# A recurrent row kernel without its matmuls on zeros in rows 1 to 13

## The chip, the core and the metric

The kernel runs on one core of a Trainium2 chip. The metric is the device time of one execution in microseconds (us). The kernel before takes 361.38 us (median of 3 runs, 361.12 to 361.85).

## What is computed

The input `x` is 32 images of 64 channels and 16 x 16 pixels. Two residual blocks follow each other:

```
x = x + (conv3x3(layernorm over channels(x)) + bias) * layer_factor
t = x as 32 sequences of 256 tokens of 64 channels
t = t + recurrence(layernorm over channels(t))
recurrence, per token:   i = sigmoid(x U_i + b_i + h V_i)
                         g = tanh   (x U_c + b_c + h V_c)
                         o = sigmoid(x U_o + b_o + h V_o)
                         c = h * c + i * g ;   h = o * tanh(c)
```

The convolution's weights are gathered from a hashed pool. Everything is 32-bit. The recurrence has 256 steps that can only run one after the other, and each needs h of the step before.

## The kernel before

The 32 images lie as two halves of 16 on the 128 partitions (64 channels each). The work goes by image row: 16 rows (r = 0 to 15) of 16 pixels (w = 0 to 15), and each pixel is one step of the recurrence for all images at once. While row r's 16 steps run, the other work of the following rows is done between them: layer norm and convolution (taps) for row r+2, second layer norm and the projections x U + b for row r+1.

Every engine has its own instruction stream, written out by hand; a stream runs strictly in its order, and semaphores connect the streams. One step goes round as follows. TensorE (`step`, L498 to L510) waits for h of the step before, and then does 24 small matmuls (8 for each of the gates i, g, o, tiles of 64 x 32 with 16 columns, all recorded at L506). ScalarE does the sigmoid of i (L754), the tanh of g (L756) and the sigmoid of o (L758). VectorE makes the new c with a scan (L939), ScalarE its tanh (L762), and VectorE the new h (`hist`, L948) and h * c (L951).

After each step TensorE's stream has side work, set by the number w in `row` (L580 to L655):

- w = 0: `center_x` of row r+2. w = 1: taps. w = 2: `var_x`, one tap. w = 3: taps. w = 4: `spread_rstd_x`. w = 5, 6 and 7: taps of row r+1 (their last).
- w = 8: `center_t` of row r+1, first half, which waits for VectorE's `tok` (L917). w = 9: `var_t` and `center_t` of the second half. w = 10: taps of row r+2. w = 11: `spread_rstd_t`, `var_t`, one tap.
- w = 12 to 15: the biases, the projections for row r+1 (L489) and one `spread_rstd_t`.

Beside these stand matmuls whose two operands are a tile of zeros (`fill`, L512 to L517): 128 x 128 weights in bf16, 256 columns, written to halves of PSUM banks that nobody reads at the time. `fill_free(halves)` does two of them for each unit, into the g bank of the next row; `fill(n)` does n into the convolution's bank. In rows 2 to 13 they stand after the steps w = 0 (2 matmuls), 1 (2), 5 (2), 8 (4, ahead of `center_t`), 9 (2, ahead of `var_t`), 12 (2, ahead of the biases), 13 (1), 14 (2, ahead of a wait for VectorE's `tn`) and 15 (2): 19 for each row. Row 1 lacks those of w = 0, 1 and 5 and has 13. Row 0, which has a function of its own (`row_0`), has 4 after w = 11 and no others. In row 14 there is no row r+2 to prepare, and `fill_free` stands in for that work too. Row 15 has no side work but `fill(6)` after each step except the last, and the kernel begins with 54 matmuls on zeros before the first input has arrived.

Of the kernel before, what the change touches and what calls it, by code (L numbers as in the profile page):

```python
# [77 lines left out]
HALF_FILL = 2  # L78
# [8 lines left out]
def metaformer_block(nc, x, pool, conv_bias, layer_factor, u, v, b, out):  # L87

    ctx = ExitStack()
    with ctx:  # L90
# [4 lines left out]
        def ps(name, shape):  # L95
            return ctx.enter_context(nc.psum_tensor(name, shape, F32))
# [54 lines left out]
        g_ps = [ps(f"g_ps_{n}", [P, 2 * HTOK]) for n in range(2)]  # L151
# [209 lines left out]
        def _(pe):  # L361
            def center_x(k):

                if k in (0, HEAD):
                    pe.wait_ge(x_head_in if k < HEAD else x_tail_in, 16 * X_DMAS)
                if k > 1:
                    pe.wait_ge(xn_done, HALVES * k)
                nc.tensor.matmul(
                    ln1_bank(k)[:, NEAR], center_mat[:],
                    x_sb[:, :, k : k + 1, :].rearrange("p b r w -> p b (r w)"), start=True, stop=True,  # L370
                ).then_inc(xc_ready, 1)

            def var_x(k):

                pe.wait_ge(sq1_ready, k + 1)
                if k > 1:
                    pe.wait_ge(xc_copied, k + 1)
                for n in range(N_TILES):
                    last = nc.tensor.matmul(
                        var1_cols(k)[:, 2 * n : 2 * n + 2], sq1[:, k % HEAD, n * P : (n + 1) * P], mean_cols[:],  # L380
                        start=True, stop=True,
                    )
                last.then_inc(var1_ready, 1)
# [11 lines left out]
            def spread_rstd_x(k):  # L395

                if k < 2:
                    pe.wait_ge(inverse1_ready, k + 1)
                else:
                    pe.wait_ge(rstd1_ready, k - 1)  # L400
                pe.wait_ge(xc_copied, k + 1)
                spread(ln1_bank(k), rstd1[:, k % 2], range(N_TILES)).then_inc(spread1_ready, 1)
# [29 lines left out]
            def taps(k, which):  # L432
                first = (TAPS_OF_1 if k == 1 else ALL_TAPS)[0]
                if which[0] == first:

                    pe.wait_ge(xn_done, HALVES * (k + 1))
                    pe.wait_ge(tok_done, 1 if k == 1 else HALVES * k)
                for tap, half in which:
                    dy, dx = divmod(tap, 3)
                    if (dy, dx, half) == (2, 0, 0):  # L440

                        pe.wait_ge(xn_done, HALVES * min(k + 2, HH))
                    if (k, tap, half) == (1, 0, 0):
                        pe.wait_ge(dve_taps_ready, 4)
                    images = slice(half * HB // 2, (half + 1) * HB // 2)
                    last = nc.tensor.matmul(  # L446
                        conv_ps.rearrange("p (b w) -> p b w", w=WW)[:, images], w_taps[:, tap, :],
                        xn[:, k + dy, images, dx : dx + WW],
                        start=(tap, half) == first, stop=(tap == TAPS - 1), skip_group_check=True,
                    )  # L450
                if which[-1] == (TAPS - 1, 1):
                    last.then_inc(conv_ready, 1)
# [33 lines left out]
            def project(k, gate, half):  # L486

                cols = tokens(half)
                last = nc.tensor.matmul(  # L489
                    z_of(gate, k % 2, cols), u_sb[:, gate, :], tn[:, cols], start=False, stop=True,  # L490
                    skip_group_check=True,
                )
                if k == 0 and half == 0:
                    last.then_inc((zi_ready, zg_ready, zo_ready)[gate], 1)
                elif gate == O and half == 1:
                    last.then_inc(proj_done, 1)

            def step(r, parity, w):  # L498

                pe.wait_ge(h_ready, WW * r + w)  # L500
                slot = (parity * WW + w - 1) % (2 * WW)
                for gate, ready in ((I, zi_ready), (G, zg_ready), (O, zo_ready)):
                    z = z_of(gate, parity, slice(w * HB, (w + 1) * HB))
                    for q in range(0, P, COL_TILE):
                        rows = slice(q // C * C, (q // C + 1) * C)
                        last = nc.tensor.matmul(  # L506
                            z[q : q + COL_TILE], v_sb[rows, gate, q : q + COL_TILE],
                            hist[rows, slot, :], start=False, stop=True, skip_group_check=True,
                        )
                    last.then_inc(ready, 1)  # L510

            def fill(n, bank=conv_bank, start=False):  # L512

                for _ in range(n):
                    nc.tensor.matmul(  # L515
                        bank[:, FAR], fill_sb[:, 0:P], fill_sb[:], start=start, stop=True, skip_group_check=True
                    )  # L517
# [62 lines left out]
            def row(r, parity):  # L580
                other = 1 - parity
                k, more_x, more_taps = r + 2, r + 2 < HH, r + 2 < HH
                taps_at = TAPS_AT_ROW_1 if r == 1 else TAPS_AT

                def fill_free(halves):
                    fill(HALF_FILL * halves, g_ps[other], True)

                for w in range(WW):
                    step(r, parity, w)
                    if w == 0:  # L590
                        if more_x:
                            center_x(k)
                        else:
                            fill_free(2)
                        if r == 1:
                            pe.wait_ge(ig_ready, WW + 1)
                            project(1, I, 1)
                        else:
                            fill_free(1)
                    if w == 1 and r > 1:  # L600
                        fill_free(1)
                    if w == 2:
                        if more_x:
                            var_x(k)
                        else:
                            fill_free(2)
                    if w == 4:
                        if more_x:
                            spread_rstd_x(k)
                        else:  # L610
                            fill_free(3)
                    if w in taps_at:
                        taps(r + 1, taps_at[w])
                    if w == 1 and r == 1:
                        pe.wait_ge(ig_ready, WW + 2)
                        project(1, G, 1)
                        pe.wait_ge(o_ready, WW + 2)
                        project(1, O, 1)
                    if w == 5 and r > 1:
                        fill_free(1)  # L620
                    if w == 8:
                        fill_free(2)
                        center_t(r + 1, 0)
                    if w == 9:
                        fill_free(1)
                        var_t(r + 1, 0)
                        center_t(r + 1, 1)
                    if w == 11:
                        spread_rstd_t(r + 1, 0)
                        var_t(r + 1, 1)  # L630
                    if w in NEXT_TAPS_AT:
                        if more_taps:
                            taps(r + 2, NEXT_TAPS_AT[w])
                        else:
                            fill_free(len(NEXT_TAPS_AT[w]))
                    if w == 12:
                        fill_free(1)
                        bias(r + 1, G)
                        pe.wait_ge(tn_done, ln2_pass(r + 1, 0) + 1)
                        bias(r + 1, I)  # L640
                        project(r + 1, I, 0)
                    if w == 13:
                        project(r + 1, G, 0)
                        spread_rstd_t(r + 1, 1)
                        fill(1)
                    if w == 14:
                        fill(2)
                        pe.wait_ge(tn_done, ln2_pass(r + 1, 1) + 1)
                        bias(r + 1, O)
                        project(r + 1, O, 0)  # L650
                        project(r + 1, I, 1)
                    if w == 15:
                        project(r + 1, G, 1)
                        project(r + 1, O, 1)
                        fill(2)  # L655

            pe.wait_ge(fill_set, 1)
# [381 lines left out]
```

## Time and profile before

| | |
|---|---|
| median of 3 runs | 361.38 us |
| the profiled execution | 361.56 us |
| its span, first to last instruction | 359.8 us |
| recurrence, first to last new h (L948) | 21.2 to 355.7 us |
| PE busy | 328.1 us (91%), 7879 matmuls |
| VectorE, ScalarE, GpSimd busy | 51%, 48%, 18% |
| matmuls on zeros recorded (L515) | 439 |
| mean granted TensorE clock | 0.995 of full |

In the rows below, PE is TensorE's matmuls and PEld its weight loads, DVE is VectorE, ACT ScalarE, POOL GpSimd. Matmuls are pipelined, so that PE's busy time holds latencies as well as work. A 32-bit matmul is recorded as two. L506 means line 506 of the kernel. PEclk is the clock granted to TensorE as a share of full speed (1.00 is 2.4 GHz, 0.50 is 1.2 GHz).

### The profile page before, as it was taken

To read this page: it belongs to the slowest core of one execution; us is meant where nothing else is said; L and a number is where in the kernel's file an instruction comes from. 1 tells how busy PE (TensorE), PEld (TensorE's weight loads), DVE (VectorE), ACT (ScalarE), POOL (GpSimd) and SP (SyncE) were. 2 spreads that over 40 slices of the span, in tenths; PEclk is the share of its full clock that TensorE was granted. 3 is DMA by queue.
4 is the path that set the end of the run, shared out by engine and by line. 5 is a ranking of instruction groups with operands and counts; after the bars stand their busy time and mean duration, and the time that the engine had idled before them with its cause. 6 is when DMAs were issued, how large, how long until landed. Compare 5 with 4: busy or idle time off the path is not lost.

```text
span 359.8 us, 18676 instructions
## 1 busy us (share of the span) xinstructions
PE 328.1 (91%) x7879; PEld 252.9 (70%) x7879; DVE 182.5 (51%) x898; ACT 173.3 (48%) x1177; POOL 63.1 (18%) x86
## 2 busy tenths in 40 slices
PE   8999999999999999999999999999999999999883
PEld 6877777676777767677776767777676777766652
DVE  4555554454555445454544545454454545545442
ACT  1464544455544445554444555444454554445342
POOL 4010212212012221201222120122212012201000
PEclk9999999999999999999999999999999999999997
DMA  8720000100010000100001000100001000010101
GB/s 162 136 47 5 2 4 5 31 4 5 3 31 4 5 5 2 34 2 5 5 2 33 5 3 4 31 5 4 2 5 34 2 4 5 3 33 5 16 5 16
DMA packets 25994, 6.36 MB, mean 18 GB/s; under 512 B 23638, under 2 KB 25734, under 8 KB 25910
## 3 DMA queue, kind: packets, MB, share of 16 engines
q1 hardware_dynamic: 21398, 4.45, 6.8%
q10 hardware_dynamic: 4320, 0.66, 1.3%
q8 instruction: 62, 1.02, 1.2%
q14 instruction: 22, 0.18, 0.2%
q0 software_dynamic: 192, 0.05, 0.1%
HBM read 3.07 MB, written 2.82 MB: 16 GB/s over the span
## 4 chain that ended last, share of the span: by engine, by line
PE 38%; ACT 26%; DVE 25%; issue 8%; DMA 2%; POOL 0%
PE i_ps L506 19%; DVE cell_ps L939 14%; DVE hist L948 11%; ACT ih L754 11%; ACT cell_ps L762 10%; PE conv_ps L446 5%; ACT cell_ps L756 5%; PE o_ps L388 2%; DMA x_sb<-in_x 2%; PE g_ps L489 2%; PE i_ps L388 2%; PE o_ps L468 1%; PE g_ps L506 1%; PE o_ps L506 1%; PE conv_ps L515 1%
## 5 line engine op out<-in xcount | busy, mean ns | idle before, releaser
L939 DVE TENSOR_TENSOR_SCAN cell_ps<-cell_ps,ih 128x32 f32<-128x32 f32 x256 | 59.3, 232 | 93.7 <-ACT cell_ps L756 90.7
L754 ACT ACTIVATE ih<-i_ps 128x16 f32<-128x16 f32 x256 | 47.5, 185 | 116.3 <-PE i_ps L506 116.0
L506 PEld LDWEIGHTS i_ps<-hist,v_sb 64*32 64x32 f32 x2040 | 39.4, 104 | 76.0 <-DVE hist L948 72.1
L446 PE MATMUL conv_ps<-xn,w_taps 128*128 128x128 f32 x540 | 90.6, 293 | 0.4
L506 PE MATMUL i_ps<-hist,v_sb 64*32 64x16 f32 x2040 | 64.1, 190 | 24.4 <-DVE hist L948 16.7
L948 DVE TENSOR_TENSOR hist<-cell_ps,o_sb 128x16 f32<-128x16 f32 x256 | 44.7, 175 | 60.1 <-ACT cell_ps L762 60.1
L446 PEld LDWEIGHTS conv_ps<-xn,w_taps 128*128 128x128 f32 x540 | 69.7, 191 | 3.8 <-issue 0.2
L762 ACT ACTIVATE cell_ps<-cell_ps 128x16 f32<-128x16 f32 x256 | 43.0, 168 | 48.5 <-DVE cell_ps L939 48.0
L506 PE MATMUL g_ps<-hist,v_sb 64*32 64x16 f32 x2040 | 58.8, 179 | 0.0
L506 PE MATMUL o_ps<-hist,v_sb 64*32 64x16 f32 x2040 | 58.8, 179 | 0.0
L316 POOL TENSOR_TENSOR rstd<-var,mhalf 128x2 f32<-128x2 f32 x31 | 22.0, 708 | 165.2 <-ACT var L744 165.2
L951 DVE TENSOR_TENSOR ih<-cell_ps,hist 128x16 f32<-128x16 f32 x255 | 44.6, 175 | 8.8
L758 ACT ACTIVATE o_sb<-o_ps 128x16 f32<-128x16 f32 x256 | 46.9, 183 | 0.1
L756 ACT ACTIVATE cell_ps<-g_ps 128x16 f32<-128x16 f32 x256 | 43.1, 168 | 0.1
L506 PEld LDWEIGHTS o_ps<-hist,v_sb 64*32 64x32 f32 x2040 | 41.2, 110 | 0.0
L506 PEld LDWEIGHTS g_ps<-hist,v_sb 64*32 64x32 f32 x2040 | 41.0, 110 | 0.0
L515 PE MATMUL g_ps<-fill_sb 128*128 128x256 bf16 x217 | 38.5, 275 | 0.0
L515 PE MATMUL conv_ps<-fill_sb 128*128 128x256 bf16 x214 | 35.0, 286 | 1.1 <-DVE fill_sb L849 1.1
L329 POOL TENSOR_TENSOR out_sb<-tok,hist 128x256 f32<-128x256 f32 (+1 forms) x16 | 11.7, 731 | 83.0 <-DVE hist L948 83.0
L515 PEld LDWEIGHTS conv_ps<-fill_sb 128*128 128x128 bf16 x214 | 19.3, 102 | 6.5 <-issue 2.4
L310 POOL TENSOR_TENSOR rstd<-var,mhalf 128x4 f32<-128x4 f32 x14 | 14.2, 1017 | 41.6 <-ACT var L721 41.6
L515 PEld LDWEIGHTS g_ps<-fill_sb 128*128 128x128 bf16 x217 | 16.3, 98 | 4.1
(122 smaller groups left out, 316.4 us busy)
## 6 DMA issues: line engine op xcount, KB each, us to landing
out<-out_sb SPq DMA_DIRECT2D x14, 128.0 KB, 2.8
x_sb<-in_x SPq DMA_DIRECT2D x2, 768.0 KB, 8.6
pool_rows<-in_L_conv_shared_weight SPq DMA_DIRECT2D x1, 704.0 KB, 4.7
x_sb<-in_x ACTq DMA_DIRECT2D x2, 256.0 KB, 6.5
out<-out_sb SPq DMA_DIRECT2D x3, 64.0 KB, 2.7
w_rows<-pool_rows SPq DMA_DIRECT2D x3, 24.0 KB, 4.5
w_rows<-pool_rows ACTq DMA_DIRECT2D x3, 24.0 KB, 4.8
out<-out_sb ACTq DMA_DIRECT2D x1, 64.0 KB, 3.4
```

The lines of the kernel that those rows point to most:

```text
L316: nc.gpsimd.tensor_tensor(rstd2[:, cols], var2[:, cols], mhalf[:, cols], ALU.pow).then_inc(rstd2_ready, 1)
L388: last = nc.tensor.matmul(bank[s * C : (s + 1) * C, HTOK + n * P : HTOK + (n + 1) * P], rstd[:, 2 * n + s : 2 * n + s + 1].broadcast_to([P ...
L446: last = nc.tensor.matmul(conv_ps.rearrange("p (b w) -> p b w", w=WW)[:, images], w_taps[:, tap, :], xn[:, k + dy, images, dx : dx + WW], ...
L506: last = nc.tensor.matmul(z[q : q + COL_TILE], v_sb[rows, gate, q : q + COL_TILE], hist[rows, slot, :], start=False, stop=True, skip_group ...
L515: nc.tensor.matmul(bank[:, FAR], fill_sb[:, 0:P], fill_sb[:], start=start, stop=True, skip_group_check=True)
L754: nc.scalar.activation(ih[:, :, 0], z_of(I, parity, cols), ACT.Sigmoid)
L756: nc.scalar.activation(zero_g_pairs[:, :, 1], z_of(G, parity, cols), ACT.Tanh).then_inc(ig_ready, 1)
L758: nc.scalar.activation(o_sb[:], z_of(O, parity, cols), ACT.Sigmoid).then_inc(o_ready, 1)
L762: nc.scalar.activation(tanh_c, c_now, ACT.Tanh).then_inc(th_ready, 1)
L939: nc.vector.tensor_tensor_scan(state, zero_g, ih[:].rearrange("p b e -> p (b e)"), 0.0, ALU.mult, ALU.add).then_inc(c_ready, 1)
L948: nc.vector.tensor_tensor(hist[:, slot, :], tanh_c, o_sb[:], ALU.mult).then_inc(h_ready, 1)
L951: nc.vector.tensor_tensor(ih[:, :, 1], c_now, hist[:, slot, :], ALU.mult).then_inc(hc_ready, 1)
```

## The change

`fill_free` does nothing in a row that still has a row r+2 to prepare (`more_x`, rows 1 to 13), and the three `fill` calls after w = 13, 14 and 15 are gone from `row` altogether, for row 14 too. `fill_free` in row 14, the 6 after each step of row 15, the 4 of row 0 and those of the start stay.

```
                 def fill_free(halves):
-                    fill(HALF_FILL * halves, g_ps[other], True)
+                    if not more_x:
+                        fill(HALF_FILL * halves, g_ps[other], True)
...
                     if w == 13:
                         project(r + 1, G, 0)
                         spread_rstd_t(r + 1, 1)
-                        fill(1)
                     if w == 14:
-                        fill(2)
                         pe.wait_ge(tn_done, ln2_pass(r + 1, 1) + 1)
                         bias(r + 1, O)
                         project(r + 1, O, 0)
                         project(r + 1, I, 1)
                     if w == 15:
                         project(r + 1, G, 1)
                         project(r + 1, O, 1)
-                        fill(2)
```

## Rows read from the trace of the kernel before

**Rows 1.** The page: busy time by engine, and the chain that ended last, by engine.

```profile
PE 328.1 (91%) x7879; PEld 252.9 (70%) x7879; DVE 182.5 (51%) x898; ACT 173.3 (48%) x1177; POOL 63.1 (18%) x86
...
PE 38%; ACT 26%; DVE 25%; issue 8%; DMA 2%; POOL 0%
```

**Rows 2.** Timeline, steps 4 and 5 of row 5: start, length, engine, line, [idle before, releaser].

```profile
130.44 0.17 DVE L948 TENSOR_TENSOR hist<-cell_ps,o_sb 128x16 f32<-128x16 f32 x1 [0.23 <-ACT cell_ps L762]
...
130.67 0.25 PE L506 MATMUL i_ps<-hist,v_sb 64*32 64x16 f32 x8
...
130.97 0.66 PE L388 MATMUL o_ps<-ident,rstd 128*64 128x128 f32 x8
130.98 0.19 ACT L754 ACTIVATE ih<-i_ps 128x16 f32<-128x16 f32 x1 [0.58 <-PE i_ps L506]
131.08 0.17 ACT L756 ACTIVATE cell_ps<-g_ps 128x16 f32<-128x16 f32 x1
...
131.28 0.23 DVE L939 TENSOR_TENSOR_SCAN cell_ps<-cell_ps,ih 128x32 f32<-128x32 f32 x1 [0.46 <-ACT cell_ps L756]
131.54 0.17 ACT L762 ACTIVATE cell_ps<-cell_ps 128x16 f32<-128x16 f32 x1 [0.19 <-DVE cell_ps L939]
131.74 0.17 DVE L948 TENSOR_TENSOR hist<-cell_ps,o_sb 128x16 f32<-128x16 f32 x1 [0.23 <-ACT cell_ps L762]
...
131.97 0.25 PE L506 MATMUL i_ps<-hist,v_sb 64*32 64x16 f32 x8 [0.34 <-DVE hist L948]
...
132.83 0.38 PE L515 MATMUL g_ps<-fill_sb 128*128 128x256 bf16 x2
...
133.05 0.17 DVE L948 TENSOR_TENSOR hist<-cell_ps,o_sb 128x16 f32<-128x16 f32 x1 [0.23 <-ACT cell_ps L762]
...
133.28 0.15 PEld L506 LDWEIGHTS i_ps<-hist,v_sb 64*32 64x32 f32 x8 [0.35 <-DVE hist L948]
```

**Rows 3.** Windows from new h to new h: rows 0, 1, 3, 5, 15.

```profile
core 0: us, PE busy (x) PEld busy (x) DVE busy (x) ACT busy (x) POOL busy (x), PEclk, DMA share, GB/s
21.20:42.48 21.28, 19.96 (x497) 16.07 (x495) 11.74 (x58) 10.92 (x77) 3.85 (x5) 1.00 0.02 4
42.48:63.56 21.08, 19.91 (x488) 15.52 (x486) 10.82 (x54) 10.57 (x74) 3.15 (x4) 1.00 0.02 4
...
84.51:105.57 21.06, 19.55 (x486) 15.02 (x484) 10.80 (x55) 10.56 (x74) 4.10 (x5) 1.00 0.02 4
...
126.51:147.46 20.95, 19.40 (x486) 14.94 (x484) 10.88 (x55) 10.49 (x74) 4.10 (x5) 1.00 0.01 4
...
335.94:355.56 19.62, 16.39 (x445) 11.29 (x444) 8.71 (x45) 8.04 (x60) 0.67 (x1) 1.00 0.07 10
```

**Rows 4.** The same view, the matmuls on zeros (L515) alone: rows 0 and 4.

```profile
21.20:42.48 21.28, 0.61 (x4) 0.31 (x4) 1.00 0.02 4
...
105.57:126.51 20.94, 3.60 (x21) 1.45 (x19) 1.00 0.09 16
```

**Rows 5.** Line L515, all its matmuls: count, duration in ns (min/median/max), first and last start.

```profile
L515 PE MATMUL g_ps<-fill_sb x217: 269/273/283, 15.4 to 330.1; 128*128 128x256 bf16 x109
...
L515 PE MATMUL conv_ps<-fill_sb x214: 272/273/421, 1.1 to 354.0; 128*128 128x256 bf16 x107
...
L515 PE MATMUL i_ps<-fill_sb x8: 269/272/273, 10.0 to 17.5; 128*128 128x256 bf16 x8
```

**Rows 6.** Timeline, steps 8 and 9 of row 5: TensorE's side work and the step after.

```profile
136.05 0.23 PE L506 MATMUL o_ps<-hist,v_sb 64*32 64x16 f32 x8
...
136.21 0.61 PE L515 MATMUL g_ps<-fill_sb 128*128 128x256 bf16 x4
...
136.66 0.39 PE L458 MATMUL i_ps<-tok,center_mat 128*128 128x128 f32 x2
...
137.21 0.25 PE L506 MATMUL i_ps<-hist,v_sb 64*32 64x16 f32 x8 [0.16 <-DVE hist L948]
...
137.52 0.39 PE L515 MATMUL g_ps<-fill_sb 128*128 128x256 bf16 x2
```

**Rows 7.** Windows: steps 5 and 6 of row 0; steps 8 and 9 of row 5.

```profile
26.70:29.34 2.64, 2.30 (x62) 1.79 (x62) 1.39 (x8) 1.07 (x8) 0.91 (x1) 1.00 0.04 9
135.90:138.52 2.62, 2.30 (x61) 1.81 (x61) 1.90 (x9) 1.72 (x12) 0.10 (x1) 1.00 0.00 0
```

**Rows 8.** The same stretches, L515 alone.

```profile
26.70:29.34 2.64, 0.00 (x0) 0.00 (x0) 1.00 0.04 9
135.90:138.52 2.62, 1.00 (x6) 0.42 (x6) 1.00 0.00 0
```

**Rows 9.** The first matmuls on zeros: two windows of L515, and the first by duration.

```profile
1.08:4.52 3.44, 3.44 (x17) 2.44 (x18) 1.00 0.69 206
4.52:7.96 3.44, 3.44 (x33) 3.08 (x32) 1.00 1.01 192
...
L515 PE MATMUL conv_ps<-fill_sb x17: 307/421/421, 1.1 to 4.5; 128*128 128x256 bf16 x17
```

**Rows 10.** The end: timeline of the last matmuls, then windows with the granted clock.

```profile
354.63 0.23 PE L506 MATMUL o_ps<-hist,v_sb 64*32 64x16 f32 x8
...
354.00:355.00 1.00, 0.69 (x27) 0.31 (x25) 0.37 (x3) 0.37 (x4) 0.00 (x0) 1.00 0.07 16
355.00:356.00 1.00, 0.00 (x0) 0.00 (x0) 0.62 (x3) 0.34 (x3) 0.00 (x0) 1.00 0.00 0
356.00:357.00 1.00, 0.00 (x0) 0.00 (x0) 0.00 (x0) 0.00 (x0) 0.00 (x0) 0.55 0.00 0
```

More of the change, by code:

```diff
@@ L585, in fill_free @@
                 def fill_free(halves):
-                    fill(HALF_FILL * halves, g_ps[other], True)
+                    if not more_x:
+                        fill(HALF_FILL * halves, g_ps[other], True)
                 for w in range(WW):
@@ L644, in row @@
                         spread_rstd_t(r + 1, 1)
-                        fill(1)
                     if w == 14:
-                        fill(2)
                         pe.wait_ge(tn_done, ln2_pass(r + 1, 1) + 1)
@@ L654, in row @@
                         project(r + 1, O, 1)
-                        fill(2)
             pe.wait_ge(fill_set, 1)
```

## The prediction

> **What bounds the kernel now.** I began with the page's busy times and its chain [rows 1]. PE looks like the bound, 91% busy, but the chain that ended last is shared: PE 38%, ACT 26%, DVE 25%. That is the mark of work that goes round between engines, so I read one step in the timeline [rows 2]. From one new h to the next (L948 at 130.44, 131.74, 133.05) it takes 1.30 to 1.31 us, through PE's i gate, ACT's sigmoid and tanh, DVE's scan, ACT's tanh, DVE's product. The first of these two steps has no zeros in it (8 spreading matmuls only), and PE idles 0.34 us before the next i gate; the second has four tap matmuls and two on zeros, which end at 133.21, before the next step's weight load at 133.28. Both last the same. So the loop of dependences is the bound, and PE's side work, zeros included, lies in its gaps.
>
> The windows by row say it for the whole recurrence [rows 3]: row 5 takes 20.95 us, which is 16 steps of 1.309; row 15 (15 steps) takes 19.62 or 1.308 a step, with zeros alone beside them. Row 1 is 0.13 longer than row 5, row 3 0.11 longer. The granted clock is 1.00 in all of them, including row 0, which has 4 matmuls on zeros in 21.28 us, where row 4 shows 21 [rows 4]; its window takes in two of a neighbouring row.
>
> **The change part by part.** *Removed matmuls.* 13 in row 1, 19 in each of the twelve rows 2 to 13, 5 at the end of row 14: 13 + 228 + 5 = 246 of 439 recorded [rows 5]. In row 4 they are 3.60 us of PE's busy time [rows 4], of which nothing comes back, since the step is 1.309 us with them and without [rows 2]. What could come back is at most what rows 1 to 14 are longer than the loop alone: against 20.94 (16 of 1.309) 0.14 in row 1, 0.12 in row 3 and 0.01, as in row 5, in each of the others [rows 3], together under 0.4 us. I take 0 as the gain: what comes next if PE is earlier is the wait for h, or in step 8 the wait for `tok`, and neither moves.
>
> *Waits.* None is added. PE comes earlier to its waits for `tok` (w = 8 and 9) and `tn` (w = 12 and 14), and what is queued behind them (the rest of the side work, then the next step) waits for the same event as before. The matmuls that remain keep their order, and no DMA is moved. These edits are 0 together, from 0 to -0.4 us with the gain above.
>
> *The cover that goes: TensorE's clock.* This is the only part that can cost. The matmuls on zeros compute nothing; what they do is keep TensorE at work. Three places show what that is worth. At the start PE did 17 of them in 3.44 us and 33 in the next 3.44, with 421 ns each at first against 273 later [rows 9, 5]: half the rate, so the lower level, though the clock column prints 1.00 there (the records of the clock have not begun). It rose after 3.4 us of work without a gap. At the end the clock fell to 0.50 inside 356 to 357 (0.55 on average), so soon after 356.0, when the last matmul had ended at 354.86 and the last second with matmuls was 0.69 busy [rows 10]. And row 0 kept 1.00 with hardly any zeros [rows 3, 4]. The changed rows lie between. The lightest stretch is steps 8 and 9, where only `center_t`, `var_t` and `center_t` stand beside the steps [rows 6]. There PE is 2.30 us busy of 2.62, of which zeros are 1.00, so 1.30 to 2.30 remain, depending on how far they overlap their neighbours; in row 0's steps 5 and 6, without zeros, 2.30 of 2.64 is real work [rows 7, 8]. So the light stretches of the changed rows are lighter than row 0's, and denser than the end. No row shows whether the level holds in such a stretch.
>
> What an episode at the lower level costs, for each step in it: at least the longer i gate on the loop. Its group of 8 takes 0.25 us [rows 2]; in the ratio of the durations 421 to 273, 1.54, it becomes 0.385, so +0.13. At most PE becomes the bound: row 4's 19.40 us busy (as row 5's) less 3.60 of zeros is 15.8, or 0.99 a step [rows 3, 4], and doubled 1.98 against 1.31: +0.67. I take the middle, 0.40. The length I take from the start, the one place where the clock rises: 3.4 us, or 2.6 steps of 1.31. One episode is then 2.6 x 0.40 = 1.04 us, between 0.34 and 1.74.
>
> How often: rows 2 to 13 have 12 such light stretches (steps 8 and 9), and as many lesser ones across the row's end, where five zeros in steps 13 to 15 and four in steps 0 and 1 go. Bounds are 0 and 24. I take 4, one light stretch in three, nearer to none because row 0 holds its level throughout: 4 x 1.04 = 4.2 us. If each of the 12 fell it would be 12.5, and with all 24 25.0.
>
> The sum against the profiled execution's 361.56 us, 1.8 of which lie around its span: 361.56 - 0 + 4.2 = 365.7. That execution stands 0.18 above the median of 361.38, so I forecast 365.5.
>
> *The notes on the clock.* The rows show the level lost 1.2 us after the last matmul [rows 10] and held while PE had short gaps [rows 2]. The Trainium skill, "TensorE: Matmul & The Clock Gate", section "Why this matters for your kernels", puts mid-kernel drops down to idle gaps between bursts of matmuls. By that rule alone the changed kernel, which does 24 matmuls in every step, would never drop, and the sum would be 361.4; it is rival B below. The same page, section "A second HAM failure mode: psum-queue depth-cycling", tells of a kernel whose short pauses between groups of matmuls made the clock swing between its levels. By that rule steps 8 and 9 are such a pattern, and the sum is the one above. The trace agrees with the first in row 0 and cannot tell them apart for lighter stretches.
>
> **The rivals.** *B: the level holds.* For it: row 0 at 1.00 with 4 matmuls on zeros [rows 3, 4], and the fact that a step's own 24 matmuls recur every 1.31 us. Against it: the changed rows bunch their real work differently, with 1.30 to 2.30 us in steps 8 and 9 where row 0 has 2.30 [rows 7, 8]. Time: 361.4, from 361.0 (the whole 0.4 gained) to 361.7. This is the side that is not slower; it decides if the lightest stretch is still enough.
>
> *C: the level falls early and does not come back by itself.* At the start it took 3.4 us of unbroken work to rise [rows 9], and the real work has gaps. For it: that. Against it: at the lower level the side work takes twice as long and fills the gaps. At 0.40 a step over 12 rows of 16 steps, 77 us: about 438; at the lowest price, 0.13, 386.
>
> *D: faster, because zeros stood before a late step.* Rows 1 and 3 each hold something late, 0.14 and 0.12 us. Its price is the 0.4 us worked out above, so 361.0; a gain that counts would have to come from something that no row shows. Against it: row 5's 20.95 us are 16 steps of the loop already [rows 3].
>
> *E: the change doesn't do what it says.* Row 14's five are removed too, though the title says rows 1 to 13. Row 15's zeros begin right behind them; this changes no sum.
>
> **How the numbers follow.** Forecast A, some episodes, 365.5: 0.55, with its own range from 362.1 (one episode of 0.7) to 386. B 0.34, C 0.07, D 0.04. What a measurement of this kernel can tell from no change is about 0.2%, 0.72 us. Slower holds A and C, 0.62; same holds B, 0.34; faster holds D, 0.04. The range of 8 in 10 must take in B, so it begins at 360.9; upward it goes to 24 episodes at the middle price, 361.4 + 25.0 = 386, which I cut to 384, since all 24 is unlikely. It leaves out C, D's far end and A's last part, about 0.14.
>
> **What would show it.** A right: the matmuls on zeros at about 193 recorded; the granted clock under 1.00 in some slices of the page between 45 and 320 us, at 0.50 in a window beginning in or just after steps 8 and 9; inside it steps longer than 1.309 by 0.13 to 0.67 us, with the i gate's 0.25 grown, and all other steps at 1.309. The count is wrong if there are 0, or over 12, such episodes. The price is wrong if an episode loses less than 0.34 or more than 1.74 us. B right: the clock 1.00 throughout and rows of 20.94 us. C right: 0.50 over most of a row, with PE busy without gaps. The prediction falls if the clock holds, if the time falls below 361.0, or if steps at full clock become longer than 1.31.

## The result and the profile after

The changed kernel takes 440.54 us (median of 4 runs, 435.16 to 444.67) against 361.56 us (median of 4, one run more than above). The ratios given here and below compare the fast runs of each kernel alone (here 435.16 and 438.51), so that they can lie under the ratio of the medians: 1.207 times the time before, with an interval of 1.203 to 1.211. The forecast was 365.5 with a range to 384. The four runs lie further apart than those of the kernel before, because the time at half clock differs from one execution to the next: the mean granted clock goes from 0.647 in the longest to 0.679 in the shortest. The profiled execution took 442.57 us, and its span is 440.7 us, 80.9 more than before.

The page of the changed kernel: busy times, TensorE's granted clock in 40 slices, and the chain that ended last by engine, which answer to [rows 1]:

```profile
PE 420.1 (95%) x7633; PEld 331.5 (75%) x7633; DVE 185.2 (42%) x898; ACT 177.6 (40%) x1177; POOL 63.2 (14%) x86
...
PEclk9999995555555555555655656556565565659999
...
PE 82%; DVE 7%; ACT 7%; issue 2%; POOL 0%; DVEq 0%
```

PE has 246 matmuls less to do and is busy for 92 us more. Its share of the chain went from 38% to 82%: the loop of dependences no longer bounds the kernel, PE does. The clock row says why. It stands at full for the first six slices of 11 us, at half for the next thirty with single better slices in between, and at full again for the last four.

Windows of the changed kernel (times from the span's start, busy times, PEclk): rows 0 and 1, the stretch before the fall, row 3, three pieces of row 7, the start of row 14, and from there to the end. They answer to [rows 3]:

```profile
21.19:42.48 21.29, 19.99 (x497) 16.11 (x495) 11.75 (x57) 10.93 (x77) 3.86 (x5) 1.00 0.01 4
42.48:63.56 21.08, 18.72 (x473) 14.29 (x471) 10.84 (x54) 10.53 (x74) 3.15 (x4) 1.00 0.02 4
63.56:66.72 3.16, 2.57 (x83) 2.11 (x83) 1.52 (x8) 1.80 (x11) 0.41 (x1) 1.00 0.48 83
...
90.51:118.83 28.32, 28.12 (x467) 22.44 (x465) 11.03 (x54) 10.90 (x73) 4.10 (x5) 0.50 0.01 3
...
203.79:216.91 13.12, 13.12 (x210) 10.86 (x208) 4.91 (x25) 4.69 (x31) 1.94 (x2) 0.50 0.01 2
216.91:220.32 3.41, 2.72 (x82) 2.05 (x82) 2.04 (x9) 2.24 (x15) 0.73 (x1) 1.00 0.01 2
220.32:231.09 10.77, 10.77 (x178) 8.21 (x177) 4.16 (x22) 3.92 (x27) 1.43 (x2) 0.50 0.01 3
...
394.85:397.81 2.96, 2.96 (x58) 2.16 (x56) 0.93 (x5) 0.61 (x5) 0.00 (x0) 0.50 0.50 87
397.81:416.86 19.05, 17.23 (x433) 12.89 (x425) 9.57 (x48) 9.20 (x66) 2.15 (x3) 1.00 0.01 3
416.86:436.48 19.62, 16.39 (x445) 11.28 (x444) 8.73 (x45) 8.05 (x60) 0.67 (x1) 1.00 0.07 10
```

Row 1, without its 13 zeros, still takes 21.08 us at full clock, and row 0 is unchanged. The clock falls at 66.72 us, three steps into row 2. Row 3 then takes 28.32 us at half clock, with PE busy in 28.12 of them, where rows 2 to 14 of the kernel before take 20.93 to 21.06. In row 7, and at the same place of rows 8 to 13, the clock rises for 3.4 us around steps 8 and 9 and falls again; such rows take 27.3 us. No zeros are there: what PE did before the rise at 216.91 is the taps of steps 5 to 7, from 211.84 on, with the steps' small matmuls between them. So real work can bring the clock back, though the same taps in rows 3 to 6 did not. In row 14, whose `fill_free` is still there, the clock rises within 3 us. By rows: row 2 costs 6.0 more than before, rows 3 to 6 7.3 or 7.4 each, rows 7 to 13 6.35 each, row 14 1.1: 6.0 + 29.4 + 44.5 + 1.1 = 81.0, the whole difference of the spans.

The timeline of PE where the clock falls (row 2, steps 1 to 3 and their side work), which answers to [rows 6]:

```profile
63.79 0.25 PE L506 MATMUL i_ps<-hist,v_sb 64*32 64x16 f32 x8 [0.30 <-DVE hist L946]
...
64.10 0.71 PE L446 MATMUL conv_ps<-xn,w_taps 128*128 128x128 f32 x4
...
65.10 0.25 PE L506 MATMUL i_ps<-hist,v_sb 64*32 64x16 f32 x8 [0.29 <-DVE hist L946]
...
65.41 0.61 PE L379 MATMUL o_ps<-mean_cols,sq 128*128 128x2 f32 x4
...
65.88 0.47 PE L446 MATMUL conv_ps<-xn,w_taps 128*128 128x128 f32 x2
...
66.72 1.22 PE L446 MATMUL conv_ps<-xn,w_taps 128*128 128x128 f32 x4
```

PE is never idle for longer than 0.30 us here. What is thin is the work: after step 1 there are two tap matmuls (four records), after step 2 two matmuls of 2 columns and one tap, and at 66.72 the next four records of taps take 1.22 us where four took 0.71 just before.

One step at half clock, step 10 of row 3, by the timeline:

```profile
107.36 1.65 PE L446 MATMUL conv_ps<-xn,w_taps 128*128 128x128 f32 x6
...
108.06 0.17 DVE L946 TENSOR_TENSOR hist<-cell_ps,o_sb 128x16 f32<-128x16 f32 x1 [0.23 <-ACT cell_ps L760]
...
108.94 0.31 PE L506 MATMUL i_ps<-hist,v_sb 64*32 64x16 f32 x8
...
109.31 0.19 ACT L752 ACTIVATE ih<-i_ps 128x16 f32<-128x16 f32 x1 [1.10 <-PE i_ps L506]
```

The new h is there at 108.23, but PE is at the taps (six records, 1.65 us; 0.93 at full clock) until 108.9, and ScalarE waits 1.10 us for the i gate in place of 0.58 [rows 2]. The next h follows 2.03 us after this one, in place of 1.309. That is the loss: at half clock the side work no longer fits into the loop's gap.

### The profile page after: what moved, and what is told of

It is laid out like the page before. It is cut to its first block, busy times and chain, and to the rows that moved or that the text cites. A ratio compares the mean times of both kernels' runs of the same rounds, so it can differ in the third digit from the quotient of the medians.

```text
span 440.7 us, 18184 instructions
## 1 busy us (share of the span) xinstructions
PE 420.1 (95%) x7633; PEld 331.5 (75%) x7633; DVE 185.2 (42%) x898; ACT 177.6 (40%) x1177; POOL 63.2 (14%) x86
## 4 chain that ended last, share of the span: by engine, by line
PE 82%; DVE 7%; ACT 7%; issue 2%; POOL 0%; DVEq 0%
PE conv_ps L446 27%; PE i_ps L506 14%; PE o_ps L388 5%; PE g_ps L506 4%; PE o_ps L506 4%; PE g_ps L489 4%; DVE cell_ps L937 4%; PE o_ps L368 3%; DVE hist L946 3%; ACT ih L752 3%; ACT cell_ps L760 3%; PE i_ps L489 3%; PE o_ps L489 2%; PE o_ps L379 2%; PE i_ps L388 2%
## 5 line engine op out<-in xcount | busy, mean ns | idle before, releaser
L446 PE MATMUL conv_ps<-xn,w_taps 128*128 128x128 f32 x540 | 142.7, 416 | 0.0
L446 PEld LDWEIGHTS conv_ps<-xn,w_taps 128*128 128x128 f32 x540 | 111.8, 292 | 3.5 <-issue 0.2
L506 PE MATMUL i_ps<-hist,v_sb 64*32 64x16 f32 x2040 | 73.6, 211 | 11.1 <-DVE hist L946 9.2
L506 PE MATMUL g_ps<-hist,v_sb 64*32 64x16 f32 x2040 | 68.0, 200 | 0.0
L506 PEld LDWEIGHTS g_ps<-hist,v_sb 64*32 64x32 f32 x2040 | 52.3, 139 | 0.0
L506 PEld LDWEIGHTS o_ps<-hist,v_sb 64*32 64x32 f32 x2040 | 52.2, 139 | 0.0
L388 PE MATMUL o_ps<-ident,rstd 128*64 128x128 f32 x188 | 25.7, 404 | 0.3 <-POOL rstd L316 0.3
L489 PE MATMUL g_ps<-tn,u_sb 128*128 128x128 f32 x64 | 22.7, 454 | 0.0
L515 PE MATMUL conv_ps<-fill_sb 128*128 128x256 bf16 x144 | 20.5, 294 | 1.1 <-DVE fill_sb L847 1.1
L489 PE MATMUL i_ps<-tn,u_sb 128*128 128x128 f32 x64 | 18.5, 387 | 0.1
```

The lines of the kernel that those rows point to most:

```text
L388: last = nc.tensor.matmul(bank[s * C : (s + 1) * C, HTOK + n * P : HTOK + (n + 1) * P], rstd[:, 2 * n + s : 2 * n + s + 1].broadcast_to([P ...
L446: last = nc.tensor.matmul(conv_ps.rearrange("p (b w) -> p b w", w=WW)[:, images], w_taps[:, tap, :], xn[:, k + dy, images, dx : dx + WW], ...
L489: last = nc.tensor.matmul(z_of(gate, k % 2, cols), u_sb[:, gate, :], tn[:, cols], start=False, stop=True, skip_group_check=True,)
L506: last = nc.tensor.matmul(z[q : q + COL_TILE], v_sb[rows, gate, q : q + COL_TILE], hist[rows, slot, :], start=False, stop=True, skip_group ...
```

## Experiments

Each run was compared with the kernel before on the same chip, which took 361.6 to 361.8 us (medians). Three theories run through the expectations: H, that a light stretch loses the clock and real work seldom brings it back; P, that each zero removed has its own share of the 79 us; and S, that one place decides.

**Zeros after steps 8 and 9 alone**, the stretch that the prediction named.

```
                 def fill_free(halves):
-                    fill(HALF_FILL * halves, g_ps[other], True)
+                    if w in (8, 9) or not more_x:
+                        fill(HALF_FILL * halves, g_ps[other], True)
```

The three `fill` calls after steps 13 to 15 are left out as in the changed kernel, here and in the next two runs with zeros at named steps.

> Of the zeros in rows 1 to 13, only those after steps 8 and 9 stay (6 in each row, 78 in all); steps 0 to 7 and 10 to 15 are as in the changed kernel. Theory H (the clock is lost in a light stretch of two or three steps, and real work hardly ever brings it back, so one bare light stretch in a row costs most of the 79 us): the fall of the changed kernel, in steps 0 to 2 of row 2 at 66.7 us, is still there, and the low level then lasts over most of rows 2 to 13; time 400 to 440. Theory P (each zero has its share, 79/246 = 0.32 us): 361.6 + 168 x 0.32 = 415, with episodes spread over the rows. Theory S (steps 8 and 9 are the one place that matters, as forecast): 361 to 362, clock 1.00 throughout.

Measured: 409.12 us (404.36 to 420.89), 1.119 times before (1.116 to 1.122). Windows of it: row 2, the start of row 3, the rest of row 3 in two pieces, row 8:

```profile
64.24:85.18 20.94, 18.10 (x471) 13.91 (x471) 10.85 (x54) 10.51 (x74) 4.11 (x5) 1.00 0.08 15
85.18:88.80 3.62, 3.03 (x86) 2.57 (x87) 1.68 (x9) 2.24 (x14) 0.87 (x1) 1.00 0.02 5
88.80:99.00 10.20, 10.20 (x179) 8.33 (x178) 4.69 (x22) 3.34 (x25) 1.07 (x2) 0.50 0.01 2
99.00:108.92 9.92, 8.72 (x216) 6.33 (x209) 4.76 (x24) 5.03 (x38) 2.16 (x3) 1.00 0.02 4
...
199.47:227.64 28.17, 27.64 (x471) 22.36 (x471) 11.11 (x55) 10.90 (x73) 4.10 (x5) 0.53 0.07 13
```

Row 2 gets through this time; the same stretch loses the clock one row later, at 88.80 us, and the zeros after steps 8 and 9 bring it back at 99.0. In other rows, row 8 for one, they do not. S is refuted: steps 0 to 2 need cover as well. The time alone also fits P (415); the windows don't, since the rows pass at 20.94 or lose up to 7.2.

**Zeros after steps 0 and 1 alone.**

```
+                    if w in (0, 1) or not more_x:
+                        fill(HALF_FILL * halves, g_ps[other], True)
```

> Of the zeros in rows 1 to 13, only those after steps 0 and 1 stay (4 in each of rows 2 to 13, 48 in all). Theory H: row 2 passes its steps 0 to 2 at full clock; the fall comes later, in a row's steps 8 to 10, and then the low level stays for most of what is left; 390 to 440. Theory P: 361.6 + 198 x 0.32 = 425, beginning in row 1. Theory S' (steps 0 to 2, where the changed kernel fell, are the one place): 361 to 362.

Measured: 401.95 us (394.59 to 409.19). Windows: row 3 to the fall, the piece at half clock, the two steps with zeros, and on to row 5:

```profile
84.50:97.30 12.80, 11.05 (x293) 8.61 (x292) 6.69 (x34) 6.79 (x46) 2.67 (x3) 1.00 0.02 4
97.30:108.09 10.79, 10.79 (x179) 8.33 (x178) 4.18 (x21) 3.94 (x28) 1.43 (x2) 0.50 0.01 3
108.09:111.00 2.91, 2.91 (x49) 1.90 (x51) 0.93 (x5) 1.24 (x6) 0.00 (x0) 0.50 0.52 90
111.00:130.28 19.28, 16.66 (x439) 12.74 (x434) 9.95 (x50) 9.39 (x68) 4.10 (x5) 1.00 0.02 4
```

The fall comes where H put it, after steps 8 and 9, and S' (steps 0 to 2 are the one place) is refuted. That it then stays for most of what is left was wrong: the zeros after steps 0 and 1 of the next row or of the one after bring the clock back. From row 3 to row 13 every row holds a piece at half clock, and rows of 23.9, 29.0 and 22.2 us follow each other. P is off in the place, since row 2 takes 20.94 us with 15 of its 19 zeros gone.

**Zeros after steps 0, 1, 8 and 9**, 10 in a row in place of 19.

```
+                    if w in (0, 1, 8, 9) or not more_x:
+                        fill(HALF_FILL * halves, g_ps[other], True)
```

> Zeros stay after steps 0, 1, 8 and 9 alone (6 in row 1, 10 in each of rows 2 to 13; 9 of the 19 of a row are gone, and row 14's last five). Theory H: both light stretches are covered, the clock stays at 1.00 and the time is that of the kernel before, 361 to 362. Theory P: 361.6 + 120 x 0.32 = 400. If the stretch of steps 11 to 15 is light enough too, H gives a fall there: above 385.

Measured: 361.81 us, 1.0004 times before (0.9994 to 1.0014), all ten runs between 361.52 and 362.26. Its page:

```profile
PE 315.9 (88%) x7759; PEld 243.5 (68%) x7759; DVE 182.4 (51%) x898; ACT 173.3 (48%) x1177; POOL 63.1 (18%) x86
...
PEclk9999999999999999999999999999999999999998
```

120 zeros fewer than before, the clock at full throughout, and no time won or lost. This also shows the prediction's first term, that a zero costs nothing where the clock is full. P is refuted. Ten runs do not make ten zeros safe for good: of the 30 runs of the kernel before that stand beside these experiments, one took 367.11 us at a mean granted clock of 0.973, where the others have 0.995 to 0.997. It was not traced, so where it lost the clock is not known.

**Rows 2 and 3 bare, all other rows as before.**

```
+                    if r not in (2, 3) or not more_x:
+                        fill(HALF_FILL * halves, g_ps[other], True)
```

The last three calls are left out in these two rows alone.

> The kernel before without the zeros of rows 2 and 3 alone (38 matmuls); rows 1 and 4 to 14 keep all of theirs. Theory H: the clock falls in row 2 or 3 and steps there take 1.4 to 2.2 us as in the changed kernel; the question is whether the kernel's own 19 zeros in row 4 bring it back. If they do within a row, the price is that of one to two rows at 7.4 us each: 367 to 377. If they only hold a level that is there, the low level lasts to row 14 and the time is 430 to 445. Theory P: 361.6 + 38 x 0.32 = 374, spread over rows 2 and 3 alone; it is told from H's first case by where the low level begins and ends. Prediction's own view (an episode ends after 3.4 us): 363 to 366.

Measured: 375.15 us, 1.036 times before (1.031 to 1.040). Windows: rows 2 and 3, the start of row 4 and the rest of it; between them, three pieces of rows 2 and 3 by clock:

```profile
64.10:88.19 24.09, 22.54 (x465) 17.68 (x465) 10.99 (x54) 10.64 (x73) 4.10 (x5) 0.71 0.07 13
88.19:115.62 27.43, 26.77 (x467) 21.26 (x466) 11.03 (x54) 10.84 (x73) 4.10 (x5) 0.56 0.01 3
...
67.41:70.83 3.42, 3.42 (x63) 2.79 (x63) 1.45 (x7) 1.19 (x11) 1.38 (x2) 0.50 0.03 5
70.83:77.65 6.82, 5.85 (x146) 4.64 (x147) 3.99 (x19) 3.60 (x26) 0.73 (x1) 1.00 0.01 2
77.65:101.55 23.90, 23.90 (x393) 18.95 (x396) 8.95 (x46) 8.60 (x58) 3.37 (x4) 0.50 0.01 2
...
115.62:119.00 3.38, 3.38 (x61) 2.34 (x59) 0.93 (x5) 1.52 (x9) 0.00 (x0) 0.56 0.45 78
119.00:137.82 18.82, 17.53 (x430) 13.49 (x429) 9.95 (x49) 9.14 (x66) 4.09 (x5) 1.00 0.02 4
```

The kernel's own zeros bring the clock back in the first 3 us of row 4 and hold it to the end. Against before, the two bare rows cost 3.1 and 6.4 us and row 4 1.3, together 10.8; the profiled execution, 372.90 us, stands 11.1 above the median of before. The prediction's view, 363 to 366, misses, but not at the first episode: it ends after 3.4 us, by real work alone, as the prediction took it. What it had not foreseen is that the clock falls again 6.8 us later, after steps 8 and 9 of row 2, and that this second episode lasts 23.9 us, to the taps of row 3. The traced execution of the run with narrow zeros in a burst (below), which up to row 6 is the changed kernel itself, begins in the same way: 3.4 us low, 6.8 us at full, 23.9 us low. The 150 us of the changed kernel's own trace are one course among several.

**Half as many zeros at every place**, 10 in a row, and **half as many after steps 0, 1, 8 and 9 alone**, 5 in a row.

```
-                    fill(HALF_FILL * halves, g_ps[other], True)
+                    fill((1 if more_x else 2) * halves, g_ps[other], True)
```

In the first run this stands at every place, with one zero in place of two after steps 14 and 15; in the second behind `if w in (0, 1, 8, 9) or not more_x`, with none after steps 13 to 15.

> Zeros at every place that the kernel before has them in rows 1 to 13, but about half as many: 10 in each of rows 2 to 13 in place of 19 (steps 0, 1, 5, 9, 12 to 15 one each, step 8 two); rows 0, 14 and 15 as before, except that row 14 has three of its last five. As many as in the run with zeros after steps 0, 1, 8 and 9 alone, but spread. Theory H (the lightest stretch decides): steps 8 to 9 have 3 zeros in place of 6, steps 0 to 1 two in place of four, so the level is less safe than in that run; if it falls anywhere, the time is 370 to 400. Theory N (the number in a row decides): as in that run, 361 to 362. Theory P (a share for each): 361.6 + 117 x 0.32 = 399.

> Zeros after steps 0, 1, 8 and 9 alone and half as many: 5 in each of rows 2 to 13 (one after steps 0, 1 and 9, two after step 8). Theory H: as in the run with half as many everywhere, since the lightest stretches have the same cover and the rest is not light: the two runs hold or fall alike, both 361 to 362, or both 370 to 400. Theory N (the number in a row decides): worse than that run by as much as that one is worse than the kernel before. Theory P: 361.6 + 180 x 0.32 = 419.

Measured: 365.09 us for the first (seven runs, 361.91 to 381.01; 1.005 times before, 1.002 to 1.008) and 395.01 us for the second (385.82 to 408.98; 1.072, 1.065 to 1.079). Of the seven, three took 379 to 381 us at a mean granted clock of 0.911 to 0.920, three 363 to 365 at 0.980 to 0.992, and one alone, 361.91 at 0.996, kept the clock as the kernel before does. In the first run's slowest execution, the timeline shows steps 8 and 9 of row 3:

```profile
95.27 0.28 PE L515 MATMUL g_ps<-fill_sb 128*128 128x256 bf16 x1
...
95.40 0.43 DVE L922 SCALAR_TENSOR_TENSOR tok<-conv_ps,lf_col,xb_sb 128x128 f32<-128x128 f32 x1 [0.29 <-issue]
...
95.89 0.49 PE L458 MATMUL o_ps<-tok,center_mat 128*128 128x128 f32 x2 [0.18 <-DVE tok L922]
...
96.70 1.20 PE L446 MATMUL conv_ps<-xn,w_taps 128*128 128x128 f32 x4
```

VectorE is idle for 0.29 us before its `tok` there, PE waits 0.18 us for it in a stretch that is thin already, and the tap matmuls at 96.70 are the first at half clock. The kernel before has the same late step (1.43 us in place of 1.31) and keeps its clock. That the late step tipped it is argued from this one trace, not shown. So ten zeros are enough for every run where the light stretches are (the run with zeros after steps 0, 1, 8 and 9), and not always enough where they are spread: N, the number alone, is refuted. H's claim that these two runs fall alike is refuted too. In their traces both fall in row 3 after steps 8 and 9, but the one with zeros at all places is back as row 5 begins, falls once more and is back for good in row 6, the other only at 202.8 us, in row 7. In these two executions the zeros elsewhere did not guard the light stretches, but the clock came back sooner with them.

**One burst of 40 zeros in row 6 of the changed kernel.**

```
                         project(r + 1, O, 1)
+                        if r == 6:
+                            fill(40)
```

> The changed kernel with 40 matmuls on zeros in one go at the end of row 6, where its clock is low. Theory H (up again, the real work loses the level at the next light stretch): the clock rises during the burst and falls again in row 7, in steps 0 to 2 or 8 to 10; the burst costs 4 to 8 us and saves at most ten steps of 0.46: 436 to 447. Theory U (the real work can hold the level, as it did in rows 0 and 1, and only the first fall was bad luck): rows 7 to 13 run at 20.9 to 21.5 us, about 400.

Measured: 440.48 us (419.69 to 445.60). Windows: the burst in two parts, row 7 to step 9, and the rest of row 7:

```profile
196.37:199.60 3.23, 3.23 (x17) 2.29 (x17) 0.24 (x2) 0.00 (x0) 0.73 (x1) 0.51 0.00 0
199.60:202.30 2.70, 2.70 (x27) 2.40 (x25) 0.00 (x0) 0.00 (x0) 0.00 (x0) 1.00 0.00 0
203.57:216.60 13.03, 10.97 (x292) 8.78 (x292) 6.94 (x34) 6.85 (x48) 2.67 (x3) 1.00 0.01 3
216.60:226.78 10.18, 10.18 (x175) 7.59 (x174) 4.00 (x20) 3.77 (x27) 1.43 (x2) 0.50 0.01 3
```

The burst raises the clock within about 3 us, row 7 runs at full through steps 0 to 9, and after the light steps 8 and 9 it is lost again. The first fall was no bad luck: rows 7 to 13 take 23.2 to 28.3 us in this trace, and U is refuted for it. Even so real work brought the clock back by itself in row 8 and kept it for 13.7 us, and one of the four runs, 419.69 us at a mean clock of 0.758, kept it longer than the rest; that one was not traced.

**The row's real work moved about**, without zeros.

```
-    1: ALL_TAPS[4:6], 2: ALL_TAPS[6:7], 3: ALL_TAPS[7:10], 5: ALL_TAPS[10:12], 6: ALL_TAPS[12:15], 7: ALL_TAPS[15:18],
+    0: ALL_TAPS[4:5], 1: ALL_TAPS[5:7], 2: ALL_TAPS[7:9], 3: ALL_TAPS[9:11], 5: ALL_TAPS[11:12], 6: ALL_TAPS[12:15], 7: ALL_TAPS[15:18],
...
-NEXT_TAPS_AT = {10: ALL_TAPS[0:3], 11: ALL_TAPS[3:4]}
+NEXT_TAPS_AT = {9: ALL_TAPS[0:1], 10: ALL_TAPS[1:3], 11: ALL_TAPS[3:4]}
...
                         fill_free(2)
+                        if more_x:
+                            bias(r + 1, G)
                         center_t(r + 1, 0)
...
                         fill_free(1)
-                        bias(r + 1, G)
+                        if not more_x:
+                            fill_free(1)
+                            bias(r + 1, G)
```

The moves of a tap from step 10 to 9 and of the bias from step 12 to 8 hold in row 1 too, which the expectation leaves out, and row 14 gets two matmuls on zeros more after step 12.

> The changed kernel, no zeros in rows 1 to 13, with its real work moved to level the row: in rows 2 to 13 one tap matmul pair from step 10 to 9, the taps of steps 1 to 5 one place earlier each (one now in step 0, two in 1, 2 and 3, one in 5), and the bias of gate g from step 12 to 8. Theory H with bunching as the cause: steps 0 to 2 are no longer light, steps 8 to 9 less so; the level is lost later or not at all; 361 to 362 if it holds, 380 to 410 if steps 8 to 10 still lose it. Theory W (the row's total work is too little, however it lies): 430 to 445, as the changed kernel.

Measured: 434.25 us (412.02 to 439.65). The number is W's, but the trace does not make it so:

```profile
42.15:55.30 13.15, 12.35 (x301) 9.72 (x299) 6.94 (x35) 6.93 (x48) 1.71 (x2) 1.00 0.01 2
55.30:58.70 3.40, 2.67 (x84) 2.04 (x85) 1.68 (x9) 1.56 (x12) 0.69 (x1) 1.00 0.03 7
58.70:64.18 5.48, 5.48 (x89) 4.20 (x90) 2.26 (x11) 2.08 (x16) 0.73 (x1) 0.50 0.02 4
```

The clock is lost earlier than in the changed kernel, at 58.70 us, after steps 10 to 12 of row 1, from which this order takes a tap and a bias. The move made another light stretch. In rows 3, 5, 7, 9, 11 and 13 the real work brings the clock back behind the taps of step 7, and it stays for 6.8 us. Whether the row's real work could hold the clock if it lay evenly stays open.

**Zeros that use less of the array**, after steps 0, 1, 8 and 9, and **the same in the burst**. By then it was open why the clock did not return in rows where PE had no gap. These zeros have 32 rows and 32 columns of weights in place of 128 and 128, and still stream 256 columns.

```
+            def fill_narrow(n, bank=conv_bank, start=False):
+                for _ in range(n):
+                    nc.tensor.matmul(
+                        bank[0:COL_TILE, FAR], fill_sb[0:COL_TILE, 0:COL_TILE], fill_sb[0:COL_TILE, :], start=start, stop=True,
...
-                        fill(HALF_FILL * halves, g_ps[other], True)
+                        (fill_narrow if more_x else fill)(HALF_FILL * halves, g_ps[other], True)
...
-                            fill(40)
+                            fill_narrow(40)
```

> The kernel with zeros after steps 0, 1, 8 and 9 alone, where the same number of matmuls on zeros in rows 1 to 13 (6 in row 1, 10 in each of rows 2 to 13) uses 32 rows and 32 columns of weights in place of 128 and 128; each still streams 256 columns, so TensorE is occupied as long. Theory T (time at work decides, as the prediction took it): 361 to 362, clock 1.00. Theory A (how much of the array works matters too, which would also be why the small matmuls of the steps did not bring the clock back in a row where PE had no gaps): the clock falls in row 2 or 3 and the time is 380 to 445.

> The changed kernel with 40 matmuls on zeros in one go at the end of row 6, as in the burst run, but with 32 rows and 32 columns of weights in place of 128 and 128. Theory T (work without gaps raises the clock): it rises inside the burst as in that run, and row 7 begins at 1.00. Theory A (the share of the array matters): the clock stays at 0.50 through the burst, each of the 40 takes about 213 ns, 8.5 us together, and row 7 begins low. The total says little either way, 430 to 455.

Measured: 468.80 us for the first, 1.278 times before (1.271 to 1.285), and 449.86 us for the second (1.233, 1.225 to 1.241). Windows of the first: the start of row 2, the rest of it, row 3:

```profile
64.09:67.50 3.41, 3.35 (x88) 2.47 (x87) 1.52 (x8) 2.04 (x14) 0.67 (x1) 1.00 0.44 77
67.50:91.97 24.47, 24.47 (x389) 19.00 (x388) 9.56 (x47) 8.72 (x61) 3.43 (x5) 0.50 0.01 3
91.97:122.48 30.51, 30.51 (x477) 23.21 (x475) 11.16 (x55) 10.97 (x73) 4.10 (x5) 0.50 0.01 2
```

And of the second: the burst, by the windows, and its 40 matmuls among the groups of instructions:

```profile
199.40:208.30 8.90, 8.90 (x65) 5.96 (x63) 0.00 (x0) 0.22 (x3) 0.20 (x1) 0.50 0.00 0
...
L522 PE MATMUL conv_ps<-fill_sb 32*32 32x256 bf16 x40 | 8.7, 415 | 0.0
```

With narrow zeros the clock falls at the same place as with none, although PE is busy in 3.35 of the 3.41 us before; and 8.7 us of narrow zeros without a gap leave it at 0.50, where some 3 us of wide ones raised it. T is refuted, in both directions. A narrow zero differs from a wide one in its rows, its columns and its weight load alike, and these three were not taken apart. The narrow ones are worse than none: they hold nothing, and at half clock they lengthen a row from 28.32 to 30.51 us.

## Why the prediction was wrong

What the kernel is bound by, the first step, held: a step is 1.309 us with zeros or without as long as the clock is full. Row 1 of the changed kernel shows it, and the run with 120 zeros fewer (1.0004). The gain of 0 held with it. No wait and no queue was added: at full clock the rows last what they lasted before.

That the clock is the only thing at stake held, and where it goes nearly so. The prediction named steps 8 and 9 first and the row's end second. The first fall came in steps 0 to 2 of row 2; steps 8 and 9 lose it in rows 7 to 13 and in several experiments. Both need cover.

The price of a step at the lower level was 0.40 us, between 0.13 and 0.67. A whole row at half clock costs 7.38 us more, 0.46 a step: near. The ends were too narrow. Steps with little side work take 1.38 us (+0.07), the step with `spread_rstd_t`, `var_t` and a tap 2.23 (+0.92).

The step that failed is the length of an episode, and with it their count. The prediction took 3.4 us from the kernel's start, where the clock rose after that much work without a gap [rows 9], and forecast four episodes of 2.6 steps.
Rival C, with a chance of 0.07, comes nearest, as most of rows 2 to 13 runs at half clock. That its 438 us lie so close to 440.54 is partly luck: its price was too low (0.40 for 0.46 a step), and it left out that the clock comes back for a while in rows 7 to 13, which saves 1.0 us in each.

Of the two rules weighed, the Trainium skill's "TensorE: Matmul & The Clock Gate", section "Why this matters for your kernels", puts drops down to idle gaps between bursts. The trace differs: the clock fell with no gap over 0.30 us. The same page of the Trainium skill, section "A second HAM failure mode: psum-queue depth-cycling", describes a clock that swings when matmul groups are broken by short pauses; the run with zeros after steps 0 and 1 swings like that (1.00 to 97.3 us, 0.50 to about 111, 1.00 again), but the changed kernel's trace mostly stays low (0.50 from 66.7 to 216.9 us).

What stays open: how far the small matmuls of a step and the 32-bit side work each count towards the clock was not taken apart, why the taps of steps 5 to 7 raise it in rows 7 to 13 of the changed kernel and not in rows 3 to 6 is not known, and no order of the real work was found that holds it without zeros.

## What to carry to other kernels

Where matmuls on zeros hold the clock in a loop that waits on other engines, look at what happens after one fall before pricing it: the question is whether the work that is left can raise the clock, and a busy PE at half clock is no sign that it can. Put the cover at the lightest stretches: ten zeros a row after steps 0, 1, 8 and 9 held the clock in all ten runs, ten spread over the row in one of seven. A row that passes without cover, like row 0 here, shows its own mix of work and not that of its neighbours.

## What the runs showed of the hardware

The granted clock depended on the size of the weights that the matmuls used, and not only on whether TensorE was at work: 40 matmuls of 128 x 128 weights raised it within about 3 us, 40 of 32 x 32 without a gap for 8.7 us did not. Matmuls whose operands are all zeros raise the clock (the burst, 0.51 to 1.00) and hold it (ten a row, 1.00 throughout, where none a row lost it at 66.7 us). In all the traces the clock was only ever at its two levels, 2.4 and 1.2 GHz; values between in the windows are stretches that hold some of each.
